# Reading the permuted records one block later in two edge sorts

### What does this kernel compute?

```python
attNorm = jax.ops.segment_sum(expAtt, rows, num_segments=n)[rows]
...
agg = jax.ops.segment_sum(res, rows, num_segments=n)
...
e_max = jax.ops.segment_max(e, dst, num_segments=M)
```

### Which lines change?

`records` moves one turn of VectorE's loop back: turn i now reads the records of block i-3 where it read those of block i-2, and the loop has one more turn. Its place within the turn, its waits (each by its own block number), its two buffers and the two PSUM tensors stay as they are. TensorE's wait in `permute(k)` for `records` k-1 (that block k-2 has been read) also stays. Both sorts are built by this code.

```diff
-            for i in range(blocks + 2):
+            for i in range(blocks + 3):
                 j, q = i % 2, (i - 1) % 2
...
                     chain(dve.tensor_tensor(hot_slot[:], s.slot_no[0:p],
                                             slot[:, q].unsqueeze(1).broadcast_to([p, SLOTS_F, BLOCK]), ALU.is_equal))
-                if 0 <= i - 2 < blocks:
-                    k = i - 2
+                if 0 <= i - 3 < blocks:
+                    k = i - 3
                     dve.wait_ge(m["permuted"], k + 1)
                     wait(dve, moved, 16 * SPANS * (k - 1))
                     dve.tensor_reduce(records[:, k % 2], ps_perm[k % 2][:, 0:2 * SLOTS_F]
```

### Where does the old version spend its time?

The page is one execution under the profiler, slowest core; times in us unless marked ns, Lnnn a source line. Parts: engine busy times, 40 slices in busy tenths (PEclk is TensorE's granted clock), DMA queues, the critical chain, the costliest instruction groups (busy, mean ns, idle before and its releaser), DMA issues. The chain is left out here.

```text
span 7742.7 us, 105071 instructions
## 1 busy us (share of the span) xinstructions
PE 5244.2 (68%) x27325; PEld 4162.3 (54%) x27325; DVE 5849.7 (76%) x15899; ACT 1122.4 (14%) x4107; POOL 4983.5 (64%) x5420
## 2 busy tenths in 40 slices
PE   5886856666666666656666666666659999999341
PEld 3553535555555555535565655665536666666330
DVE  7887845777777777778888888888857777777997
ACT  0000011000000000021111111111222222222230
POOL 2331315777777777737777777777337777777992
PEclk7555577787877777778878788778758888888555
DMA  1000034444444444434444444444433323332427
GB/s 32 3 3 8 3 87 125 134 135 134 134 135 134 135 134 135 132 100 131 131 131 131 131 131 130 132 130 130 119 71 58 63 58 63 58 62 58 120 92 181
DMA packets 504021, 777.10 MB, mean 100 GB/s; under 512 B 121545, under 2 KB 364222, under 8 KB 503442
## 3 DMA queue, kind: packets, MB, share of 16 engines
q0 software_dynamic: 202656, 454.22, 22.5%
q1 hardware_dynamic: 292838, 304.95, 14.5%
q10 hardware_dynamic: 7948, 11.21, 0.6%
HBM read 698.60 MB, written 71.36 MB: 99 GB/s over the span
## 5 line engine op out<-in xcount | busy, mean ns | idle before, releaser
L700 POOL DMA_INDIRECT att_kv_e<-kv,gnn_idx x3336 | 3184.0, 954 | 1192.4 <-issue 970.4
L777 PE MATMUL att_ps_sum<-att_vals,att_hot 128*125 128x136 f32 x6672 | 1309.9, 354 | 1500.5 <-DVE att_vals L829 1499.8
L777 PEld LDWEIGHTS att_ps_sum<-att_vals,att_hot 128*125 128x125 f32 x6672 | 1103.2, 240 | 1711.2 <-DVE att_vals L829 1701.7
L700 POOL DMA_INDIRECT max_rows<-rows,gat_idx x1128 | 1066.0, 945 | 567.6 <-issue 327.5
L764 PE MATMUL att_ps_q<-qs,att_hot_t 125*128 x6672 | 1208.1, 342 | 27.7 <-DVE att_hot_t L817 27.7
L802 DVE TENSOR_TENSOR att_prod<-att_ps_q,att_kv_e 128x512 f32<-128x512 f32 x834 | 573.7, 688 | 817.1 <-DMA att_kv_e<-kv,gnn_idx 531.6
L764 PEld LDWEIGHTS att_ps_q<-qs,att_hot_t 125*128 125x128 f32 x6672 | 1153.1, 259 | 29.5 <-issue 29.5
L1863 DVE CUSTOM_DVE_ANT_0 max_junk<-max_far,max_ps_b 125x256 bf16<-125x256 bf16 x2256 | 792.4, 416 | 259.4 <-PE max_ps_b L1827 259.4
L788 ACT ACTIVATE att_ps_dve<-att_clipped 128x32 f32<-128x32 f32 x834 | 167.7, 201 | 3770.5 <-DVE att_clipped L837 3770.5
L845 DVE TENSOR_TENSOR acc<-acc,att_ps_sum 125x136 f32 x1668 | 485.2, 291 | 126.2 <-DVE acc L845 20.1
L823 DVE TENSOR_REDUCE att_dots<-att_prod 128x32 f32<-128x512 f32 x834 | 563.1, 675 | 0.1
(11 more groups left out here) (447 smaller groups left out, 7078.9 us busy)
## 6 DMA issues: line engine op xcount, KB each, us to landing
att_local<-gnn_loc_rows SPq DMA_DIRECT2D x834, 128.0 KB
att_kv_e<-kv,gnn_idx POOLq DMA_INDIRECT x3336, 3.0
max_local<-gat_loc_rows SPq DMA_DIRECT2D x282, 128.0 KB
gs_local<-gat_loc_rows SPq DMA_DIRECT2D x141, 256.0 KB, 3.2
outs<-ex_y SPq DMA_DIRECT2D x25, 896.0 KB
max_rows<-rows,gat_idx POOLq DMA_INDIRECT x1128
ans_late<-outs SPq DMA_DIRECT2D x11, 896.0 KB
ans_early<-outs SPq DMA_DIRECT2D x8, 896.0 KB
```

Source lines behind the costliest of these rows:

```text
L700: pool.indirect_dma_start(rows(j, e), None, source, bass.IndirectOffsetOnAxis(ap=g.idx[:, t:t + 1], axis=0))\
L777: ins = pe.matmul(ps_sum[j % 2][0:NODE_TILE, p * 256:p * 256 + SUMS], hot[:, j, PAIR * p + e, :], vals[:, j % 2, PAIR * p + e, :], start=e ...
```

### How long did it take before?

| what | value |
|---|---|
| time, median of 3 (7745.61 to 7746.48) | 7746.48 us |
| the profiled execution's own time | 7744.69 us |
| its span | 7742.7 us |
| VectorE (DVE) busy, whole span | 5849.7 us, 76% |
| TensorE (PE) busy, whole span | 5244.2 us, 68% |
| GpSimd (POOL) busy, whole span | 4983.5 us, 64% |
| 139 to 595 us (`gnn` loop), 456 us long | PE 381.11, DVE 374.67, ACT 16.67, POOL 171.07 us busy; granted clock 0.50 |
| 697 to 1000 us (`gat` loop), 303 us long | PE 252.85, DVE 245.56, ACT 10.81, POOL 115.36 us busy; granted clock 0.50 |

### What did the forecast say?

The prediction took a VectorE-TensorE ring of 11.78 us per block as the bound, then VectorE at 9.99 us. Idle of 114.4 + 24.1 - 16.6 = 121.9 us, less 3 and 2, saves 117 us: 7630 us, range 7620 to 7646.

### Did it help?

The edit saved 1.5% of the run time.

The changed kernel took 7630.99 us (median of 4, 7630.34 to 7632.1), the kernel before 7746.06 us in the same comparison. The ratio is 0.9852, with a 95% interval of 0.9835 to 0.9869. The change therefore takes 115 us, 1.5%, off the kernel; the interval is 13 us wide to either side. In a second measurement later on, the changed kernel was 110.5 us under the kernel before (7633.41 against 7743.93 us).

A forecast was written before the change was run, and what follows sets the result against it.

The forecast's parts named there:

- a ring through both engines: Block loop of both sorts: 8.20 us permuting plus 3.4 us from read to end of moves fill the 11.78 us period.
- VectorE would bind next, at 9.99 us and a little: Block loop after the change: VectorE's own work, 11.78 less 1.79 us idle, sets the period at 9.99 us.
- The 0.05 us a block: Completion wait of the slot one-hot, formerly hidden by idle time: about 0.05 us in each of 67 blocks, 3 us.
- 9.86 us: TensorE's time per block, from the start of one permutation to the end of the ranks, close behind VectorE's 9.99 us.
- The saving in the loops: VectorE's idle time before and in the record reads of both sorts, less what must stay: 121.9 us saved.
- the price of the drain: End of each sort: the last two permutations run back to back, about 1 us per sort, 2 us together.
- the idle time less 3 us for the completion waits: Both sort loops: 121.9 us of removable idle time, less 3 us for slot one-hot completion waits over 67 blocks.
- The forecast saving of 117 us: Whole kernel: 121.9 us idle time, less 3 us completion waits and 2 us for the last permutations, leaves 117 us.
- The forecast way to slower: Sort loops: TensorE's ranks and permutation, through VectorE's ranks read, take about 12.1 us a block; kernel near 7768 us; chance 0.02.

### Why was the prediction right?

Forecast were 7630 us in a range of 7620 to 7646 us; measured were 7630.99 us.

**The main step was right: the old period was a ring through both engines.** The prediction said that VectorE's moves wait behind its read of the permuted records, that the read waits for TensorE's permutation, and that the next permutation waits for the moves. Reading a block later breaks this, and a block takes 10.03 us instead of 11.78 us. That is the main cause of the 115 us: the two sort loops together became 119.3 us shorter. Two tests show it. In the kernel before, one more VectorE operation of 1.15 us per block cost 0.8 us in total ahead of the read and 80.9 us behind it. And with the one wait put back into the changed kernel, while it still read the older block, the period was 11.78 us again and the kernel took 7756.15 us against 7742.93 us.

**That VectorE would bind next, at 9.99 us and a little, was right.** The period is 10.03 us, and the same 1.15 us operation in the changed kernel cost 81 us, 67 times its length and its completion wait. The 0.05 us a block that the prediction put on top, without a row for it, came out as 10.03 - 9.99 = 0.04 us. (The completion wait delays what follows by 0.11 us in all, as the last part shows; 0.08 us of that was already in the 9.99 us, which counts the slot one-hot to its very end.) TensorE was put too close behind it. The prediction gave it 9.86 us from rows in which TensorE stood still between blocks, which include the end of the last matmul. With four more matmuls per block TensorE ran without a gap, and its own part came out as 9.65 us. This did not move the forecast, since 9.65 and 9.86 us are both under 10.03 us.

**The saving in the loops was right, and the price of the drain was too small.** The drain is what a sort still has to do after its last moves. From the first moves to the last, the first sort shrank from 585.0 - 128.7 = 456.3 us to 514.2 - 128.8 = 385.4 us, and the second from 989.8 - 686.5 = 303.3 us to 878.1 - 623.2 = 254.9 us: 70.9 + 48.4 = 119.3 us, where the idle time less 3 us for the completion waits had given 118.9 us. What follows the last moves grew by 7.8 us in the first sort (from 18.4 to 26.2 us until the second sort starts) and by 2.5 us in the second (from 24.4 to 26.9 us until the next stage's first load). The prediction allowed 2 us for both, where it came to 10.3 us. It thought of the last two permutations, and not of GpSimd, which gets its last blocks of records a turn later and must still scatter them one after another, each block only when the scatters of the block before have landed. In the second sort nothing else shows, and it costs the 2.5 us. In the first sort a gap comes on top. The drain of the first sort, in the timeline of the changed kernel:

```profile
518.45 0.26 DVE L425 TENSOR_REDUCE gnn_records<-gnn_ps_perm 128x48 f32<-128x96 f32 x1 [2.13 <-PE gnn_ps_perm L480]
518.76 0.96 POOL L509 DMA_INDIRECT gnn_table<-gnn_records,gnn_dest_sb  x1 [0.30 <-issue]
524.73 0.97 POOL L509 DMA_INDIRECT gnn_table<-gnn_records,gnn_dest_sb  x1 [5.01 <-issue]
526.97 0.26 DVE L425 TENSOR_REDUCE gnn_records<-gnn_ps_perm 128x48 f32<-128x96 f32 x1 [8.27 <-DMA gnn_table<-gnn_records,gnn_dest_sb]
527.65 0.96 POOL L509 DMA_INDIRECT gnn_table<-gnn_records,gnn_dest_sb  x1 [1.95 <-DVE gnn_records L425]
...
533.01 0.96 POOL L509 DMA_INDIRECT gnn_table<-gnn_records,gnn_dest_sb  x1 [1.88 <-DMA gnn_table<-gnn_records,gnn_dest_sb]
...
535.53 0.96 POOL L509 DMA_INDIRECT gnn_table<-gnn_records,gnn_dest_sb  x1 [0.30 <-issue]
```

TensorE is done by 526.4 us, and GpSimd ends ten microseconds later, two blocks behind. With the read behind the moves instead, so that records come to GpSimd earlier, the last scatter starts at 531.2 us. The gap of 5.01 us holds up all that follows it: the read of the last block at 526.97 is released by the landing of the scatter at 524.73, and the scatter at 527.65, whose records were read at 518.45, can only have waited for that landing too (the view names the read at 526.97, which is that of the block after). If the gap were the usual 0.30 us, the last scatter would start about 4.7 us earlier, an estimate from these rows, so the gap is over half of the 7.8 us. The kernel before has one of 3.84 us before the same scatter, the 114th, and there it cost nothing, because GpSimd had caught up before the last permutation ended. All fourteen traces show it at the 114th scatter, between 3.84 and 5.33 us long; what it is was not settled.

**That the forecast was met to 1 us is luck.** The traces account for 119.3 - 10.3 = 109.0 us, or 109.2 us by the start of the next stage (1014.2 to 905.0 us). The forecast saving of 117 us was thus 8 us too high for what the change itself does, and that lies in the term for the drain. The spans of the two profiled executions differ by 112.5 us, so 3.3 us more came from later stages in which no line differs. In the profiled executions of this study that part took between 6723.6 and 6734.9 us, so 3 us there are scatter, and so are the 6 us between 109 us and the medians' 115 us, whose interval is 13 us to either side; the repeated measurement gave 110.5 us. The range of 7620 to 7646 us was not luck: 109 us less than 7746 us is 7637 us.

**The forecast way to slower did not occur.** It was a longer ring through the ranks at TensorE's half clock. In the changed kernel the ranks were ready before VectorE read them, and even with 0.80 us more TensorE work per block the period was 10.45 us, not 12.1.

### What carries over to other kernels?

If two engines show idle time in every turn and neither is full, look for a wait in the order of an engine's instructions that ties this turn's result to the next turn's input, and move the consumer behind the instruction that feeds the other engine. Whether it reads a turn later or only further down the same turn, the period is the same. The nearer place drained 5.2 us faster in the traces here. After that a wait on the freed engine that idle time used to hide, such as the one for an operation's own completion, is worth moving too (7 to 8 us here). Test a suspected ring with one extra operation put on either side of the wait: in this kernel it cost nothing on one side and its full length on the other.

### What did the runs show of the hardware?

**TensorE stayed at 1.2 GHz while it was busy all the time.** In the stretch from 200 to 500 us TensorE is busy 294.87 us of 300 in the changed kernel, and 300.00 us with the four matmuls more. The stretch in the latter kernel (its length, the busy time of PE, PEld, DVE, ACT and POOL with instruction counts, the granted clock as a share of 2.4 GHz, the DMA share and GB/s):

```profile
200.00:500.00 300.00, 300.00 (x1379) 214.18 (x1378) 287.68 (x289) 13.12 (x58) 127.18 (x87) 0.50 0.03 4
```

The granted clock is 0.50 throughout (the ends of matmuls are modelled in the profile, so a busy time of 300.00 us says that matmuls followed one another without a gap), and a matmul of 96 columns with its own weight load comes every 0.20 us in all kernels. The Trainium skill says in "TensorE: Matmul & The Clock Gate", Part 1, that "the default state is throttled, and activity releases the throttle". This trace does not agree: TensorE had no idle time for 300 us and the clock did not rise. The measurement decides here. Between the two sorts of the changed kernel, from 560 to 600 us, the granted clock was 0.86 with TensorE busy 23.80 us of 40, nearly all of it in matmuls of 500 columns. Had the clock gone to 2.4 GHz, the changed kernel should hardly have been faster, since VectorE sets its period; no run shows that.

**Waiting for an operation's own completion costs 0.11 us.** The instruction behind the 1.15 us slot one-hot starts 1.18 us after that one's start with the wait and 1.07 us without, which is 0.08 us before it has ended. The section "The DRAIN you can't avoid" of the Trainium skill's "VectorE: DVE Perf Modes" reports eight copies to take the same time with a semaphore after each as with one after the last only, and adds that an operation that is not held (not made to wait for the earlier ones to finish) starts earlier. Here the latter is seen, and over 67 blocks it brought the next stage forward by 7 to 8 us.

**GpSimd's scatters lengthen beside VectorE's two-input operations, and VectorE's do not.** In the kernel with the read behind the moves:

```profile
331.61 1.19 DVE L400 TENSOR_REDUCE gnn_place_i<-gnn_ps_a 125x20 int32<-125x1000 f32 x1
331.96 0.96 POOL L509 DMA_INDIRECT gnn_table<-gnn_records,gnn_dest_sb  x1 [3.98 <-DVE gnn_records L431]
...
334.37 2.82 DVE L415 TENSOR_TENSOR gnn_hot_low<-sort_low_no,gnn_low 125x5120 f16<-125x5120 f16 x1
334.49 3.52 POOL L509 DMA_INDIRECT gnn_table<-gnn_records,gnn_dest_sb  x1 [0.30 <-issue]
```

A scatter is 0.96 us long beside the reads out of PSUM and 3.52 us beside `hot_low`, which itself takes 2.82 us, as in the kernel before, where no scatter runs beside it. Every lengthened scatter between 150 and 500 us, in this trace and in those of the kernel before and the changed kernel, ends about 0.8 us after the VectorE operation beside it (here 338.01 against 337.19 us), whatever that operation's length. So it looks as if the scatter stands still until the operation is over, rather than running slowly. The Trainium skill's "GPSIMD Engine Reference", section Specifications, gives the SBUF interfaces as shared with VectorE, with contention for instructions with two SBUF inputs. The trace agrees, and shows which of the two gives way here. It cost nothing in the loop, where GpSimd has room.
